# Two mask products at a time on 32-row tiles of TensorE, with the expert chunks issued in pairs

### Which function is being tuned?

```python
def _L0_ffn_ref(x, router_w, router_b, weights1, bias1, weights2, bias2):
    ...
    logits = x_flat @ router_w.T + router_b
    routed_idx = jnp.argmax(logits, axis=-1)

    def expert_mlp(w1, b1, w2, b2):
        h = jax.nn.relu(x_flat @ w1 + b1)
        return jax.nn.relu(h @ w2 + b2)
    y_all = jax.vmap(expert_mlp)(weights1, bias1, weights2, bias2)
    out_flat = y_all[routed_idx, jnp.arange(n)]
    ...
...
x = x + _L0_xattn_ref(_layernorm(x, axis=-1), ctx_1024, mask_BxS2_bk0, ...)
x = x + _L0_ffn_ref(_layernorm(x, axis=-1), ...)
x = x + _L1_xattn_ref(_layernorm(x, axis=-1), ctx_1024, ctx_1024, ...)
x = x + _L1_ffn_ref(_layernorm(x, axis=-1), ...)
```

### What was edited?

The table `notsel` now lies in rows 0 to 31 and again in rows 32 to 63. `up0(k)` is called for even k alone and does two chunks: it waits until both banks are free, issues the two weight products, and then the two mask products, each with 32 rows of contraction, one on rows 0 to 31 and one on rows 32 to 63. The pair stands where the odd chunk stood, but for the first and third pair: the first begins at the old place of chunk 0, the third takes the place of chunk 5. The orders of ScalarE and VectorE are as before.

```diff
-                nc.vector.tensor_copy(notsel[:], spread(C["notsel"], 2, EH0)).then_inc(sem["notsel_ready"], 1)
+                nc.vector.tensor_copy(notsel[0:E0], spread(C["notsel"][0:E0], 2, EH0))
+                nc.vector.tensor_copy(notsel[E0:2 * E0], spread(C["notsel"][0:E0], 2, EH0)).then_inc(
+                    sem["notsel_ready"], 1)
...
                     if k >= 2:
-                        pe.wait_ge(sem["h_ready"], NC0 * b + k - 1)
-                    mm(bank[2 + k % 2][:], w1[:, k], xt_b[:, b % 2], True, False)
-                    mm(bank[2 + k % 2][:], flat(notsel[:, k * 4:(k + 1) * 4]), oht[:, b % 2], False, True).then_inc(
-                        sem["h_psum"], 1)
+                        pe.wait_ge(sem["h_ready"], NC0 * b + k)
+                    for n in range(2):
+                        mm(bank[2 + n][:], w1[:, k + n], xt_b[:, b % 2], True, False)
+                    for n in range(2):
+                        rows = slice(n * E0, (n + 1) * E0)
+                        mm(bank[2 + n][:], flat(notsel[rows, (k + n) * 4:(k + n + 1) * 4]), oht[rows, b % 2], False,
+                           True).then_inc(sem["h_psum"], 1)
...
                 up0(0)
-                up0(1)
                 down0(0)
...
-                up0(2)
                 spare(8, 9)
...
                 spare(2)
-                up0(3)
+                up0(2)
...
                 spare(3)
-                up0(4)
                 down0(3)
                 probs_t1(0)
-                up0(5)
+                up0(4)
...
                 spare(5)
-                up0(6)
...
                 spare(6)
-                up0(7)
+                up0(6)
                 out1(1)
```

### What does the profiler show before the change?

How to read it: one execution, slowest core, us unless ns; L and a number is a source line. 1 busy time by engine, 2 the same in 40 slices (tenths; PEclk the granted TensorE clock), 3 DMA queues, 4 the chain that set the end, 5 groups by cost and what they waited for, 6 DMA issues and landing times.

```text
span 272.0 us, 4346 instructions
## 1 busy us (share of the span) xinstructions
PE 230.9 (85%) x1316; PEld 159.8 (59%) x1316; DVE 162.4 (60%) x560; ACT 111.5 (41%) x210; POOL 89.6 (33%) x103
## 2 busy tenths in 40 slices
PE   7668789957999977998969988779999699999970
PEld 2345435443457653556634555556888698899960
DVE  3898722368274979285684556484866576455440
ACT  1110122323355323336314254345665346677630
POOL 4175301133110206110625032062362566444441
PEclk9999999999999999999988999999999869999996
DMA  6996999999999980000110001343010013232200
GB/s 226 411 430 235 247 238 242 263 234 255 232 230 270 255 206 29 0 2 0 39 40 0 2 33 44 98 120 91 30 61 19 15 62 98 59 89 80 77 13 0
DMA packets 26742, 34.51 MB, mean 127 GB/s; under 512 B 1857, under 2 KB 24517, under 8 KB 26466
## 3 DMA queue, kind: packets, MB, share of 16 engines
q1 hardware_dynamic: 24274, 25.55, 38.5%
q10 hardware_dynamic: 720, 5.55, 4.9%
q0 software_dynamic: 1728, 3.16, 3.5%
HBM read 12.01 MB, written 23.15 MB: 129 GB/s over the span
## 4 chain that ended last, share of the span: by engine, by line
PE 62%; DVE 24%; ACT 5%; issue 3%; DMA 1%; ACTq 1%; POOL 1%; SPq 0%; DVEq 0%; POOLq 0%
PE bank L879 55%; PE bank L889 5%; DVE sh L532 2%; DVE max L535 1%; DVE xn_c L628 1%; DMA x_a<-x_in 1%; DVE st_A L617 1%; DVE xn_d L628 1%; DVE oh L532 1%; DVE st_B L617 1%; PE bank L943 1%; ACT pt L397 1%; DVE x_b L532 1%; DVE xn_b L628 1%; ACT ex L438 1%
## 5 line engine op out<-in xcount | busy, mean ns | idle before, releaser
L325 POOL DMA_INDIRECT out<-x_a x30 | 29.4, 979 | 39.0 <-DVE x_a L639 37.7
L879 PE MATMUL bank<-xt_b,w 128*128 128x512 f32 x64 | 34.6, 624 | 2.8 <-ACT oht L397 2.8
L879 PE MATMUL bank<-ht,w 128*128 128x512 f32 x64 | 33.2, 603 | 0.0
L397 ACT ACTIVATE ht<-bank,pk 128x512 f32<-128x512 f32 x32 | 21.9, 683 | 20.5 <-PE bank L879 20.4
L535 DVE TENSOR_REDUCE max<-bank 128x16 f32<-128x512 f32 x20 | 13.6, 682 | 21.9 <-PE bank L879 21.8
L377 POOL DMA_INDIRECT sorted_tokens<-row,pos x16 | 15.7, 984 | 16.9 <-DVE pos L653 12.4
L438 ACT ACTIVATE ex<-sh 128x512 f32<-128x512 f32 x16 | 10.1, 630 | 26.8 <-DVE sh L532 26.7
L879 PEld LDWEIGHTS bank<-vblk,pt 128*128 128x128 f32 x128 | 16.0, 193 | 3.3 <-ACT pt L397 1.9
L397 ACT ACTIVATE pt<-bank 128x512 f32<-128x512 f32 x20 | 11.8, 591 | 13.2 <-PE bank L889 13.2
L879 PE MATMUL bank<-vblk,pt 128*128 128x36 f32 x128 | 15.9, 270 | 1.4 <-ACT pt L397 1.4
L879 PEld LDWEIGHTS bank<-xt_b,w 128*128 128x128 f32 x64 | 11.0, 195 | 10.1 <-issue 7.4
(11 more groups left out here) (207 smaller groups left out, 502.7 us busy)
## 6 DMA issues: line engine op xcount, KB each, us to landing
sorted_tokens<-empty_row SPq DMA_DIRECT2D x16, 1156.5 KB, 17.6
slot_in<-sorted_tokens SPq DMA_DIRECT2D x30, 128.5 KB, 2.1
fc<-fc_in ACTq DMA_DIRECT2D x1, 2048.0 KB, 10.0
proj<-proj_in ACTq DMA_DIRECT2D x1, 2048.0 KB, 14.4
w<-w_in ACTq DMA_DIRECT2D x2, 512.0 KB, 5.0
x_a<-x_in SPq DMA_DIRECT2D x1, 768.0 KB, 6.9
cst<-consts SPq DMA_DIRECT2D x1, 695.0 KB, 5.7
pk<-pack SPq DMA_DIRECT2D x1, 577.0 KB, 4.5
```

The lines of the kernel that those rows point to most:

```text
L325: nc.gpsimd.indirect_dma_start(out=out_rows, out_offset=bass.IndirectOffsetOnAxis(ap=down[:, r, D:].bitcast(U32), axis=0), in_=down[:, r, ...
L397: nc.scalar.activation(dst, src, func, **kw).then_inc(sem[ready], 1)
L879: return nc.tensor.matmul(dst, lhsT, rhs, start=start, stop=stop)
```

### How fast was the old version?

| | us |
|---|---|
| median of 3 runs | 275.17 (273.37 to 275.71) |
| profiled execution | 273.9, span 272.0 |
| PE busy | 230.9 (85%) |
| DVE busy | 162.4 (60%) |
| ACT busy | 111.5 (41%) |
| mask products (oht, notsel), 32 | 12.4 busy, 387 ns each |
| chain that ended last | PE 62%, DVE 24%, ACT 5% |

### Did it help?

Run time went up by 6.2%.

The change made the kernel slower: 291.61 us median (289.03 to 296.25, 4 runs) against 275.44 (273.37 to 281.89, 4 runs), a ratio of 1.0616 with a 95% interval of 1.0545 to 1.0687, about 16 us. Ratios are those of executions in the faster of two states, and the profiled execution of the change was in the slower one: it took 296.25 us at a mean granted clock of 0.933, while the other three had 0.949 to 0.969.

A forecast was written before the change was run, and what follows sets the result against it. The prediction took TensorE to bound the kernel from about 36 to 174 us. Its batch terms, 1.5 + 0.9 + 1.5 + 1.3, made about 5 us slower, taken as 4 after absorption: 279 us, range 275 to 283.

The forecast's parts named there:

- Masks side by side save up to 0.21 us a pair, 3.4 in all: On TensorE, at each of 16 pairs: overlapped mask products save 0.21 us, less or nothing if tile switches drain the engine.
- The first down product of a batch begins about 0.8 us later, and in the first batch the second one too: At each batch's start, ScalarE evacuates only after the pair: 1.6 us in the first batch, about 0.8 in the others.
- Chunk 2 leaves the wait for the normalised tile in the third batch, about 0.9 us: Third batch: chunk 2, moved behind the wait for VectorE's normalised tile, puts about 0.9 us of product on the path.
- At the last pair ScalarE's queue holds TensorE up for about 0.6 us in three batches: Last pair: chunk 6's 0.69 evacuation goes ahead of two TensorE needs next, about 0.6 us in each of three batches.
- Some is absorbed: Part of the about 5 us is absorbed, as layer 0's output product comes about 1 us earlier; 4 is taken.
- The sum of about 5: Total loss over the four batches, 1.5 + 0.9 + 1.5 + 1.3 us, with the masks side by side.

The follow-up runs named there:

- both repairs: Against the pairs without small tiles: each full-row mask right behind its own weight product, and ScalarE's order following the pairs; 278.95 us beside 275.71, ratio 1.013.

### Why was the prediction wrong: the direction held, the size was a quarter?

The forecast was 279 us, range 275 to 283, and the kernel took 291.61 beside 275.44: 16 us more, where 4 were forecast.

The main cause is order: the change issues expert chunks in pairs with both masks (the small products that blank out experts that were not chosen) at the end, ScalarE can evacuate them only in lumps behind a pair, and its own unchanged order puts those lumps ahead of tiles that TensorE needs sooner. With the pairs alone, on the whole array and without a small tile, the kernel took 289.83 us against 275.48, and its second and third batch were 3.2 and 3.8 us longer at full clock. With each mask behind its own product and ScalarE's order fitted to the pairs, again without small tiles, it took 278.95 against 275.71: 14.4 us of loss became 3.2. In the trace of the change TensorE waits 11.6 us for four tiles from ScalarE for which the kernel before shows no wait.

Step by step:

- *Masks side by side save up to 0.21 us a pair, 3.4 in all.* This step failed. The masks did overlap, but a pair took 2.14 us against 2.15 for two single chunks: they begin 0.10 late, and the next product comes 0.32 behind them. With single small-tile masks in the old order each mask cost 0.20 more than on the whole array, and the kernel took 286.58 us against 275.48, a part of it at half clock ahead of its first mask. The Trainium skill, "TensorEngine Tiling (Array Packing)", Key Properties, says that a change of tiling mode drains the engine, while different tiles run in parallel; the trace fits both: the two masks took 0.39 us together, and the changes cost 0.10 ahead of them and 0.11 behind. The prediction named this possibility and still booked the saving in its sum.
- *The first down product of a batch begins about 0.8 us later, and in the first batch the second one too.* Held: in the second batch it came 0.92 later. It shows as 4.9 us of waits for hidden chunks, six of them where five were forecast, the longest 0.9. Moving each mask, on the whole array, behind its own product took them away.
- *Chunk 2 leaves the wait for the normalised tile in the third batch, about 0.9 us.* Its mechanism held: the wait grew from 0.85 to 2.31 us. It is not known how much of that reached the end; with the waits for hidden chunks, routing tile, query and attention output repaired it was still 1.92, and TensorE's clock fell behind it.
- *At the last pair ScalarE's queue holds TensorE up for about 0.6 us in three batches.* Right cause, too small: 0.9 each, 2.8 in all.
- *Left out: the same queue at the second pair.* This step failed too. The prediction looked for ScalarE's order only at the last pair. Chunk 2 stands ahead of the routing tile and the query in that order, and cost 2.5 us in two waits for the one and 1.4 for the other. With ScalarE's order alone altered, and the small tiles kept, these and the last pair's waits were gone, and the kernel took 285.88 us.
- *Left out: the second copy of the mask table.* It put about 0.75 us onto VectorE's chain ahead of the first batch.
- *Some is absorbed.* The wait for xn_b, the normalised tile behind layer 0's attention, did shrink (2.8 to 1.8), and shorter ones for o, xn_c and pn (attention output, a normalised tile, probabilities; 1.4, 0.7 and 0.4) went, 3.5 us in all. But they were offset by longer ones for pt, the transposed probabilities (1.4 to 2.5), and xn_d, the normalised tile above.

The sum of about 5 does not follow from the prediction's own terms either: delays of 1.6 + 3 x 0.8, 0.9 and 3 x 0.6 make 6.7, and 0.21 for each of the 11 pairs whose saving the delays do not hold yet leaves 4.4, not 5.2.

With what the trace shows in place of the terms, no saving, 4.9 for hidden chunks, 1.5 for the normalised tile, 2.8 at the last pair and 3.9 at the second make 13.1 us; the other waits take off 3.5 and add 1.1, and the table adds 0.75, so about 11.5.

The rest is in part clock. At one and the same mean granted clock, 0.969, an execution of the change spanned 287.1 us and one of the kernel before 272.8, so 14.3 us are not explained by a lower clock, and about 3 of them stay open; the other executions of the change had 0.933 to 0.964. Single executions at like clocks also part order from tiles, roughly: with the pairs alone one spanned 283.6 us at 0.965, where the kernel before had 273.7 at 0.967 and the change 288.4 at 0.964. That puts about 10 us on order and about 5 on the tiles; by the medians, 289.83 and 291.61, the tiles cost 1.8, so their share lies between the two.

### What carries over to other kernels?

Before bundling work on one engine, walk through the fixed order of the engine that consumes it, at every place where the bundle moved, and ask what stands behind the late result in that queue: the price is paid by the unrelated tiles. Signal each part as soon as it is done, even inside a bundle. Small tiles of the array pay only if what overlaps between two changes of shape is longer than the two changes: here 0.21 us was gained and 0.21 paid.

### What was not expected of the hardware?

One change to 32-row tiles and back cost 0.20 us around a 512-column mask product (1.27 us a chunk against 1.07), as much as the product itself holds the engine. And TensorE's clock took a share that no single wait explains. In the altered kernels it stood at 1.2 in place of 2.4 GHz in more stretches, as behind a wait of 1.92 us with both repairs in, where a down product then took 1.92 us and not 1.02; the kernel before lost its clock at 140 us too, behind a wait of 1.87 us. But with the pairs alone it kept the full clock behind a wait of 2.22 us for the same tile, and it had lost it at 34 us, ahead of the first pair, where the same product took 2.07 us and not the 1.12 of the kernel before. What sets the clock in such places stays open here; that the waits which the pairs open lower it is not shown.
